# One kernel, three orders of work: late weights issued between rows, mixing that normalises at the end of a step, a delta solve prepared in triangle halves

**Trace summary.** The page is one execution under the profiler, slowest core; times in us unless marked ns, Lnnn a source line. Parts: engine busy times, 40 slices in busy tenths (PEclk is TensorE's granted clock), DMA queues, the critical chain, the costliest instruction groups (busy, mean ns, idle before and its releaser), DMA issues. The chain is left out here.

```text
span 4118.0 us, 153476 instructions
## 1 busy us (share of the span) xinstructions
PE 3572.1 (87%) x53687; PEld 2518.6 (61%) x53687; DVE 3116.7 (76%) x11539; ACT 2360.2 (57%) x6928; POOL 1731.4 (42%) x2544
## 2 busy tenths in 40 slices
PE   5779999999999977889888898988888887588886
PEld 5646666666666655666666666666666666434444
DVE  5746555555555565999999999999999999567776
ACT  3546666666666655666666666666666664233332
POOL 3437666666676653122222222222222222444444
PEclk9979999999999999999999999999999998899999
DMA  4000000000000003122212222221222122200001
GB/s 108 0 0 1 1 0 0 0 0 0 0 0 0 1 20 70 34 44 44 45 37 44 44 40 43 44 44 36 47 43 45 35 47 41 55 1 0 0 0 42
DMA packets 354298, 108.85 MB, mean 26 GB/s; under 512 B 291641, under 2 KB 344401, under 8 KB 353745
## 3 DMA queue, kind: packets, MB, share of 16 engines
q1 hardware_dynamic: 351456, 100.17, 11.6%
q10 hardware_dynamic: 2288, 1.18, 0.1%
HBM read 54.09 MB, written 47.19 MB: 25 GB/s over the span
## 5 line engine op out<-in xcount | busy, mean ns | idle before, releaser
L723 POOL TENSOR_SCALAR soft_probs<-soft_probs,soft_inv 128x128 f32<-128x128 f32 (+1 forms) x1024 | 763.2, 763 | 384.4 <-DVE soft_inv L765 384.4
L1385 ACT COPY delta_featT<-delta_ps_f 128x512 f32<-128x512 f32 x1024 | 580.4, 617 | 404.6 <-PE delta_ps_f L1500 404.3
L821 ACT ACTIVATE soft_probs<-soft_probs,soft_neg_max 128x128 f32<-128x128 f32 (+1 forms) x1024 | 452.4, 444 | 341.4 <-DVE soft_neg_max L781 341.4
L759 DVE COPY soft_probsT<-soft_ps_t 128x768 f32<-128x768 f32 x256 | 245.1, 957 | 477.6 <-PE soft_ps_t L899 477.6
L1500 PE MATMUL delta_ps_f<-const_ident,delta_feat_k 128*128 128x128 f32 x2048 | 423.6, 289 | 126.4 <-issue 64.8
L1224 DVE SCALAR_TENSOR_TENSOR delta_feat_q<-delta_y_q 128x256 f32<-128x256 f32 x1024 | 500.5, 489 | 23.4 <-ACT delta_y_k L1411 21.4
L1231 DVE TENSOR_TENSOR delta_feat_k<-delta_y_k 128x256 f32<-128x256 f32 x1024 | 431.7, 422 | 0.0
L1500 PE MATMUL delta_ps_f<-const_ident,delta_feat_q 128*128 128x128 f32 x2048 | 393.4, 274 | 0.1
L1485 PE MATMUL delta_ps_j<-w_delta_qkvb,delta_hT 128*128 128x512 f32 x768 | 385.4, 610 | 0.5 <-ACT delta_hT L1402 0.5
L1323 DVE TENSOR_TENSOR delta_products<-delta_solved,delta_coeff 128x31 f32<-128x31 f32 (+15 forms) x992 | 376.5, 380 | 5.9
L1514 PE MATMUL delta_ps_g<-delta_featT 128*32 128x65 f32 x16384 | 351.1, 224 | 27.7 <-issue 20.7
(11 more groups left out here) (283 smaller groups left out, 7936.8 us busy)
## 6 DMA issues: line engine op xcount, KB each, us to landing
delta_lanes<-scratch_gram SPq DMA_DIRECT2D x64, 272.0 KB, 3.8
scratch_solved<-delta_solved SPq DMA_DIRECT2D x64, 256.0 KB, 3.3
delta_inverse<-scratch_solved SPq DMA_DIRECT2D x256, 64.0 KB, 2.3
scratch_gram<-delta_gram SPq DMA_DIRECT2D x128, 68.0 KB
scratch_gram<-delta_gram SPq DMA_DIRECT2D x256, 34.0 KB, 2.2
scratch_before<-residual SPq DMA_DIRECT2D x32, 128.0 KB, 1.8
scratch_after<-residual SPq DMA_DIRECT2D x256, 16.0 KB, 1.5
residual<-scratch_after SPq DMA_DIRECT2D x32, 128.0 KB, 2.1
```

Of the source, the lines that this page charges most:

```text
L723: pool.tensor_scalar(probs[w][:, i, cols], probs[w][:, i, cols], inv[w][:, i, j:j + 1], None, ALU.mult).then_inc(probs_ready, 1)
L821: mm = act.activation(probs[w][:, i, cols], probs[w][:, i, cols], ACT.Exp, scale=-1.0, bias=neg_max[w][:, i, j:j + 1], accum_out=sums[w][: ...
L1385: act.copy(featT[i][:, :, :].rearrange("p n (c s) -> p c n s", c=2)[:, :, :, 0:L], ps_f[i][:, :].rearrange("p (c n s) -> p c n s", c=2, s= ...
```

**Starting point.**

| what | value |
|---|---|
| time before, median of 3 | 4116.86 us |
| the profiled execution's own time | 4119.84 us |
| its span | 4118.0 us |
| busy over the span: TensorE (PE), VectorE (DVE), ScalarE (ACT), GpSimd (POOL) | 87%, 76%, 57%, 42% |
| busy from 2600 to 2700 us (delta): PE, DVE, ACT, POOL | 90.69, 96.98, 67.75, 27.24 us |
| busy from 200 to 220 us (mix1): PE, DVE, ACT, POOL | 14.16, 14.67, 12.02, 11.93 us |
| busy from 20 to 40 us (start): PE, DVE, ACT, POOL; share of the DMA engines | 0, 1.47, 0, 0.59 us; 0.79 |

**Computes.**

```python
x = x + L0_attn_a(ln(x))   # decayed linear attention
x = x + L0_ffn(ln(x))      # channel mixing ("mix1")
x = x + L0_attn_b(ln(x))   # softmax attention, 16 heads
x = x + L0_ffn(ln(x))      # channel mixing ("mix2")
x = x + L1_attn_a(ln(x))   # delta-rule attention
x = x + L1_ffn(ln(x))      # x @ sign(W).T
x = x + L1_attn_b(ln(x))   # rotary attention
x = x + L1_ffn(ln(x))
```

```python
xr = mu_r * x + (1.0 - mu_r) * x_prev
xk = mu_k * x + (1.0 - mu_k) * x_prev
r = sigmoid(xr @ W_r.T)
k_act = relu(xk @ W_k.T) ** 2
out = r * (k_act @ W_v.T)
```

```python
key_denom = einsum(cumsum(hk) one step before, hk); key_denom[0] = 1
hb = sigmoid(b) * key_denom
hk = hk / (key_denom + EPS)
def step(W, inp):
    q_t, k_t, v_t, b_t = inp
    v_old = k_t @ W
    new_v = b_t * (v_t - v_old)
    W = W + outer(k_t, new_v)
    return W, q_t @ W
```

**Patch.** In the first block SyncE no longer waits for the first rows and no longer issues the late loads. In the attention it issues two late loads after each of its row loads, in an unrolled loop. In the mixing every engine handles its oldest item first within a step, so that the normalising of the item before comes last on VectorE; the statistics and the normalised tile have two buffers each, as before. In the delta solve the passes over the 32 x 32 lane matrices touch only what the lower or upper triangle needs, in halves of 16 rows; the small operations are regrouped; the solve operations are spread before each of the four feature operations of a slot, and in the slot in which a solve begins they come behind all four.

```diff
@@ -120,7 +120,6 @@
                  (weight["a_bk"][:, :], w["L0_attn_a_bk"].unsqueeze(1)), (weight["a_bq"][:, :], w["L0_attn_a_bq"].unsqueeze(1)),
                  (weight["a_bo"][:, :], w["L0_attn_a_bo"].partition_broadcast(P))]
         early += [(const[key][:, :], cst[key]) for key in EARLY_TABLES]
-        late = late_loads(cst, w, const, weight, raw)
         x_tiles = x.rearrange("b (j p) d -> p (b j) d", p=P)
         block = ctx.enter_context(nc.Block())
 
@@ -129,13 +128,9 @@
             with nc.allow_non_contiguous_dma(reason="bias columns, a few hundred words each"):
                 for dst, src in early[0::2]:
                     sp.dma_start(dst, src).then_inc(loaded, 16)
-                for done in heads_in:
-                    sp.wait_ge(done, 16)
                 for u in range(2):
                     cols = slice(TB * (sum(HEAD) + u), TB * (sum(HEAD) + u + 1))
                     sp.dma_start(residual[:, cols, :], x_tiles[:, cols, :]).then_inc(x_in[u], 16)
-                for dst, src in late:
-                    sp.dma_start(dst, src).then_inc(late_in, 16)
 
         @block.scalar
         def _(act):
@@ -275,7 +270,7 @@
             dve.tensor_tensor(weight["sign"][:, :], weight["sign"][:, :], ps_fold[:, P:2 * P], ALU.subtract)
 
 
-def decayed_attention(nc, x, residual, const, weight, heads_in, x_in):
+def decayed_attention(nc, x, residual, const, weight, heads_in, x_in, late, late_in):
 
 
     LAG = 4
@@ -303,12 +298,14 @@
         @block.sync
         def _(sp):
 
-            item = lambda b: x[bass.ds(b, 1)].rearrange("b (j p) d -> p (b j) d", p=P)
             head = sum(HEAD)
-            with sp.Fori(0, (B - head) // 2 - 1) as i:
-                for u in range(2):
-                    sp.wait_ge(x_in[u], 16 * (i + 1))
-                    sp.dma_start(tiles(residual, 2 * i + (head + 2 + u)), item(2 * i + (head + 2 + u))).then_inc(x_in[u], 16)
+            share = -(-len(late) // (B - head - 2))
+            with nc.allow_non_contiguous_dma(reason="bias columns, a few hundred words each"):
+                for n, b in enumerate(range(head + 2, B)):
+                    sp.wait_ge(x_in[b % 2], 16 * (n // 2 + 1))
+                    sp.dma_start(tiles(residual, b), x[b:b + 1].rearrange("b (j p) d -> p (b j) d", p=P)).then_inc(x_in[b % 2], 16)
+                    for dst, src in late[share * n:share * (n + 1)]:
+                        sp.dma_start(dst, src).then_inc(late_in, 16)
 
         @block.gpsimd
         def _(pool):
@@ -467,6 +464,8 @@
 
             def step(s, u, live):
                 if live(0):
+                    if begun(s - 1):
+                        pool.wait_ge(rstd_done, count(s - 1, 2))
                     ln_rstd(pool, mv[u], spread[:, :], rstd[u][:, :], const["neg_half"][:, 0:TB], ln_done, rstd_done, s)
                 if live(4):
                     x = tiles(residual, s - 4)
@@ -480,12 +479,9 @@
             dve.wait_ge(zeroed, 4)
 
             def step(s, u, live):
-                if live(1):
-                    dve.wait_ge(rstd_done, count(s - 1, 2))
-                    if begun(s - 3):
-                        dve.wait_ge(xt_turned, count(s - 3))
-                    ln_apply(dve, xn[1 - u], tiles(residual, s - 1), mv[1 - u], rstd[1 - u], xn_ready)
                 if live(0):
+                    if begun(s - 1):
+                        dve.wait_ge(ln_done, count(s - 1, 4))
                     ln_stats(dve, tiles(residual, s), stats, mv[u], ln_done, s)
                 if live(4):
                     dve.wait_ge(o_done, count(s - 4))
@@ -500,6 +496,11 @@
                         dve.wait_ge(r_done, count(s - 4))
                     dve.scalar_tensor_tensor(out=xr[u][:, :], in0=xT[u][:, 1:1 + S], scalar=weight["mix_mu_r"][:, 0:1],
                                              in1=xs[u][:, 0:S], op0=ALU.mult, op1=ALU.add).then_inc(mixed, 1)
+                if live(1):
+                    dve.wait_ge(rstd_done, count(s - 1, 2))
+                    if begun(s - 3):
+                        dve.wait_ge(xt_turned, count(s - 3))
+                    ln_apply(dve, xn[1 - u], tiles(residual, s - 1), mv[1 - u], rstd[1 - u], xn_ready)
             pipelined(dve, B, LAG, step)
 
         @block.scalar
@@ -510,6 +511,15 @@
                     if begun(s - 5):
                         act.wait_ge(o_done, count(s - 5))
                     act.activation(ka[1 - u][:, :], kr[1 - u][:, :], ACT.Square).then_inc(ka_ready, 1)
+                    act.wait_ge(r_done, count(s - 3))
+                    if begun(s - 5):
+                        act.wait_ge(gated_ready, count(s - 5))
+                    act.activation(gate[1 - u][:, :], ps_r[1 - u][:, 0:S], ACT.Sigmoid).then_inc(gate_ready, 1)
+                if live(2):
+                    act.wait_ge(k_done, count(s - 2))
+                    if begun(s - 4):
+                        act.wait_ge(ka_ready, count(s - 4))
+                    act.activation(kr[u][:, :], ps_k[u][:, 0:S], ACT.Relu).then_inc(kr_ready, 1)
                 if live(1):
                     act.wait_ge(xt_turned, count(s - 1))
                     if begun(s - 3):
...
@@ -517,16 +527,6 @@
                         act.wait_ge(k_done, count(s - 3))
                     act.copy(xT[1 - u][:, 1:1 + S], ps_x[1 - u][:, 0:S])
                     act.activation(xs[1 - u][:, 1:1 + S], ps_x[1 - u][:, 0:S], ACT.Copy, scale=weight["mix_nu_r"][:, 0:1]).then_inc(xs_ready, 1)
...
@@ -534,18 +534,6 @@
             wr, wk_before, wv, wk_own = (weight["sq_a"][:, i, :] for i in (3, 4, 5, 6))
 
...
@@ -557,6 +545,18 @@
                         pe.wait_ge(gated_ready, count(s - 5))
                     pe.matmul(ps_o[1 - u][:, 0:D], ka[1 - u][:, 0:P], wv, start=True, stop=True)
                     pe.matmul(ps_o[1 - u][:, D:2 * D], ka[1 - u][:, P:S], wv, start=True, stop=True).then_inc(o_done, 1)
+                if live(2):
+                    pe.wait_ge(xs_ready, count(s - 2))
+                    if begun(s - 4):
+                        pe.wait_ge(kr_ready, count(s - 4))
+                    pe.matmul(ps_k[u][:, 0:S], wk_own, xT[u][:, 1:1 + S], start=True, stop=False)
+                    pe.matmul(ps_k[u][:, 0:S], wk_before, xT[u][:, 0:S], start=False, stop=True).then_inc(k_done, 1)
+                if live(1):
+                    pe.wait_ge(xn_ready, count(s - 1, 2))
+                    if begun(s - 3):
+                        pe.wait_ge(xs_ready, count(s - 3))
+                    pe.transpose(ps_x[1 - u][:, 0:P], xn[1 - u][:, 0, :], const["ident"][:, :])
+                    pe.transpose(ps_x[1 - u][:, P:S], xn[1 - u][:, 1, :], const["ident"][:, :]).then_inc(xt_turned, 1)
             pipelined(pe, B, LAG, step)
 
 
@@ -965,11 +965,11 @@
     LATE = ["Q12", "Q13", "Ta0", "Tb0", "O0", "Ta1", "Tb1", "O1"]
 
     COLUMNS = L - 1
-    PREPARE = 14
+    PREPARE = 16
     LANE_OPS = PREPARE + 2 * COLUMNS
 
-    OPS_TO = {6: 2, 7: 4, 8: 13, 9: 18, 10: 26, 11: 31, 12: 36, 13: 41, 14: 46, 15: 51}
-    OPS_NEXT = {0: 56, 1: 62, 2: 68, 3: 76}
+    OPS_TO = {6: 3, 7: 6, 8: 14, 9: 20, 10: 28, 11: 33, 12: 38, 13: 43, 14: 48, 15: 53}
+    OPS_NEXT = {0: 58, 1: 64, 2: 70, 3: 78}
     DEN_SLOT, O_SLOT, STATS_SLOT, APPLY_SLOT, AGAIN_SLOT = {13: 0, 2: 1}, {4: 0, 7: 1}, 2, 11, 14
     w_qkvb = weight["delta_qkvb"][:, :].rearrange("p (h c) -> p h c", c=QKVB)
     with ExitStack() as ctx:
@@ -1275,7 +1275,14 @@
 
             def solve_op(item, n, w):
 
-                across = lambda t: t.unsqueeze(1).broadcast_to([P, L, L])
+                HALF = L // 2
+                low_rows = ((slice(0, HALF), slice(0, HALF)), (slice(HALF, L), slice(0, L)))
+
+                def on_diagonal(t):
+
+                    a = t[:, 0:1]
+                    return bass.AP(a.tensor, a.offset, [a.ap[0], [HALF * (L + 1), 2], [L, HALF], [1, HALF]])
+
                 square = lambda t: t[:, :].rearrange("p (t s) -> p t s", t=L)
                 scaled_g = square(products)
                 out = solved[w]
@@ -1287,32 +1294,35 @@
                     dve.reciprocal(isk, lanes[:, :, L]).then_inc(lane_done, 1)
                     return
                 dve.wait_ge(lane_done, count(item, LANE_OPS, n))
-                if n == 1:
-                    dve.tensor_tensor(scaled_g, G, across(isk), ALU.mult).then_inc(lane_done, 1)
-                elif n == 2:
-                    dve.tensor_tensor(scaled_g, scaled_g, square(const["strict32"]), ALU.mult).then_inc(lane_done, 1)
+                if n in (1, 2):
+                    rows_of, cols_of = low_rows[n - 1]
+                    dve.tensor_tensor(scaled_g[:, rows_of, cols_of], G[:, rows_of, cols_of],
+                                      isk[:, cols_of].unsqueeze(1).broadcast_to([P, HALF, cols_of.stop]), ALU.mult).then_inc(lane_done, 1)
                 elif n == 3:
-                    dve.tensor_reduce(kd, scaled_g, AX, ALU.add).then_inc(lane_done, 1)
-                elif n == 4:
```

(55 more changed lines are left out.)

**Outcome.** Change in run time: -1.7%.

The changed kernel takes 4048.97 us (median of four runs, 4047.34 to 4050.94) against 4117.38 us for the kernel before on the same chip: 68.4 us less, a ratio of 0.9831 with a 95% interval of 0.9819 to 0.9843. The profiled execution spans 4045.5 us, against 4118.0 before.

A forecast was written before the change was run, and what follows sets the result against it. VectorE, 97% busy, was taken to bind the delta stage, with TensorE at 91%. From 4117 us, 25 for the start, 10 for the mixings and 65 for the delta stage were taken off: 4017 us, range 3980 to 4058.

The forecast's parts named there:

- The start: Start of the kernel: with the late loads moved between row loads, the first block ends with VectorE's copies; 25 us less.
- The mixings: Channel mixing: normalising last removes VectorE's rstd wait, but another loop of about 3.0 us leaves 0.15 us per step, 10 us.
- The triangle halves: Delta stage, VectorE's passes over 1,024 elements: halves save 1.1 us per item, 1.2 with one small operation fewer.
- The wait for the lanes: Delta stage: the first solve operation's wait for the lanes' transfer, 1.5 us per item, should go with the later begin.
- TensorE then stands close behind, so I count three quarters: Delta stage: TensorE, at about 53 us of a 58.5 us item, limits the gain; 65 us counted of 86.
- the way to the other side: Whole kernel: new orders make engines wait for each other more than they save, ending near 4135 us; slower 0.04.
- the 86: Delta stage: gain from halves and lanes' wait together, 2.7 us times 32 items, before the discount for TensorE.

**Why the direction was right and the size too large.**

Forecast were 4017 us, 100 us less than before, in a range of 3980 to 4058. Measured were 4048.97 us, 68.4 less. Most of the gain lies in the delta stage, 42.8 of the 72.5 us between the two traces: preparing the solve in triangle halves took 41.7 us off, beginning it behind its first slot's features 33.0, and spreading the solve operations before each feature gave 31.9 back. Next comes the start with 24.9 us. That spreading is the main cause of the missing third: it puts solve operations that wait for each other directly behind each other, and stood in no term of the sum.

- **The start, forecast 25 us less.** The block that held SyncE's 38 late loads ended at 38 us; it should end when VectorE's copies end. Measured were 24.9 us at the attention's first transpose, and with the loads put back into the first block alone the kernel took 4075.36 us, 26 us more than the changed one. The attention itself took 88.2 us with these loads among its rows and 88.3 us with them back in the first block, so no contention shows. Right.
- **The mixings, forecast 10 us less.** The wait for GpSimd's rstd should go, but a loop over ScalarE's square, TensorE's products and ScalarE's evictions should hold the step at about 3.0 us. The trace has 3.07 us for the step that was looked at, an average of 3.03 us over the first mixing against 3.13 before, and 7.9 us less for both stages; with the old mixing put back alone, the stages took 3.2 and 5.6 us longer again. Right; the timed runs of that experiment are too close to show it (4.5 us, overlapping intervals).
- **The triangle halves, forecast 1.2 us per item, 38 us.** Alone, in the old order of before, they shortened the delta stage by 41.7 us; in the new order, by taking them away, 31.6 us. Right in mechanism and near in size. Of the 10 us between the two, 4 are one more pair of solve operations directly behind each other per item (26 with the halves in the new order, 25 without). The two coefficient operations also meet GpSimd's work more in the new order: they take 1.98 us together there against 1.62 in the old one, where the single one took 1.67 and 1.43, so 0.12 us per item or 4 us more. The last 2 us are within what this stage varies.
- **The wait for the lanes, forecast 1.5 us per item, 48 us.** The wait of VectorE before the first solve operation did go: with the old interleaving it was 49.2 us in total when the solve began at the head of its slot, 6.3 when it began behind the slot's four features. Between these two kernels the delta stage shrank by 33.0 us. The term was sized too large by 15 us: 6 us of waiting stayed, and 8 us are two more pairs of solve operations per item, which the late begin puts side by side. The rest is within what this stage varies.
- **"TensorE then stands close behind, so I count three quarters", 21 us held back.** This step failed. In the run that gained most, with the old interleaving and the late begin, an item took 56.1 us, 2.4 less than before. VectorE stayed busy for 97% of the time from 1750 to 3250 us and waited for TensorE in no row. TensorE was busy for 92% there, and was no bound.
- **The spreading of the solve operations, no term in the sum.** It was named only as part of the way to the other side, and there as engines that wait for each other. What it does is put two solve operations directly behind each other, where features stood between them: 26 such pairs per item in place of 15. Each solve operation waits for the one before. With something else between them, the two overlap at their ends; side by side, the second starts 0.12 us later (0.44 us from start to start for 247 elements in place of 0.32). With the old interleaving restored and all else as changed, the kernel took 4018.26 us, ratio 0.9753 (0.9736 to 0.9769), with 17 pairs; with all solve operations of a slot behind its features it took 4189.01 us, ratio 1.0169 (1.0152 to 1.0186), with 64. The delta stage grew from 1778.1 to 1810.0 and to 1950.3 us, which is 0.111 and 0.115 us for each pair and item more. The three points lie nearly on one line. The 26 pairs against 15 are not all the spreading's: two of them come with the late begin.

So in the delta stage the halves and the late begin brought 74.7 us, near the 86 that the prediction had by its sizes, and the spreading took 31.9 of it. The prediction expected 86 us, held 21 back for TensorE, and missed the 32 of the spreading. The held-back part covered most of that loss, for a reason that was not there: that the total came within its range is in part luck.

The Trainium skill, "VectorE: DVE Perf Modes", section "The DRAIN you can't avoid", says that eight copies take as long with a semaphore after each as with one after the last. No run here makes that comparison, as the semaphores were in all kernels. What the runs vary is whether an independent operation stands between the two, and there the order has a price: 0.12 us for each pair, 32 us over this kernel.

VectorE operations that are stretched while GpSimd works were a rival for the missing gain, since the solve's product of 255 elements went from 0.41 to 1.21 us on average. But in the kernel before the same division by GpSimd stretched a q feature to 2.12 us. The time beyond the usual of each operation's shape adds up to 151 us over the delta stage before, 145 after the change, and 150 in the run that won 32 us by VectorE's order alone, so it explains none of the loss. What the kernel would gain without it was not measured by a run.

**What to carry to other kernels.**

Where a chain of small dependent operations is woven into independent work on the engine that binds, count how many of them end up directly behind each other, and price each such pair by start-to-start times; in this kernel the busy times didn't show it. Here one dependent operation in each gap was better than two. Before you discount a gain because another engine is nearly as busy, look for a wait for that engine; and look at what a block's end waits for when an engine only issues loads there.

**What the runs showed of the hardware that was not expected.**

- Two VectorE operations of which the second waits for the first start 0.12 us further apart than the same operation and an independent one (median of 48 shapes, 40 of them between 0.10 and 0.13 us), while the busy time shown stays the same (0.41 us at 247 elements).
- A VectorE tensor_tensor of 255 elements that reads both inputs from SBUF and started 0.23 us into GpSimd's division of 1,024 elements ended 0.28 us behind it, in all 31 items in which the two met in the changed kernel: 2.00 us in place of 0.41, while GpSimd's own operation took 1.95 us.
